# A quarter of each entry of x fetched a second time as 32-wide squares and transposed on VectorE

### Which function is being tuned?

```python
x = x + ffn(lora(x, A, B, ids), W, bias, gate_w, in_scale, out_scale)   # x: 8 x 512 x 2048, f32

def lora(x, A, B, ids):                       # rank 16, 8 adapters, one per entry of the batch
    Bx = einsum('bni,bri->bnr', x, B[ids])
    return einsum('bnr,bor->bno', Bx, A[ids])

def ffn(x, W, bias, gate_w, in_scale, out_scale):   # here x is what lora returned
    routing = softmax(x @ gate_w.T)           # 8 ways
    return x * (routing @ in_scale) @ sign(W).T * (routing @ out_scale) + bias
```

### What does the change do?

The last four of an entry's 16 chunks are no longer transposed by TensorE. SyncE fetches that quarter of x (1 MB) once more, in four transfers of 32 partitions with runs of 512 bytes, in an order in which 32x32 squares turned by VectorE give the transposed chunks (feature `n*128 + c*32 + i` on partition `n*32 + i`). The rows of B for these chunks are permuted alike, once, at the start. TensorE has 12 chunks of transposes an entry, ScalarE 12 copies, VectorE four new operations, in slots 0 to 3. The slots of the remaining transposes are packed, the last `product_x` moves from slot 7 to 6 and the tile fold with it. GpSimd's last bias block waits for its load alone. In the first loads the squares stand where the last block of x of entry 0 stood, and that block is loaded behind the last weights, ahead of the bias.

```diff
+    x_sq = x.rearrange("b (g j) (q n c) -> b q n j g c", j=SQ, q=Q, n=CQ)
+        xd = sb("x_squares", [P, S // SQ, CQ, SQ], F32)
...
-        FIRST = {1: 5, 2: 7, 3: 9, 4: 11, 5: 13, 6: 15, 11: 16, 12: 17, 13: 18, 15: 19}
-        SECOND = {0: 4, 1: 6, 2: 8, 3: 10, 4: 12, 5: 14}
+        FIRST = {1: 5, 2: 7, 3: 9, 4: 11, 11: 12, 12: 13, 13: 14, 15: 15}
+        SECOND = {0: 4, 1: 6, 2: 8, 3: 10}
+        SQUARES = {0: 0, 1: 1, 2: 2, 3: 3}
-        GROUP = {1: 0, 3: 1, 5: 2, 7: 3}
-        FOLD = 7
+        GROUP = {1: 0, 3: 1, 5: 2, 6: 3}
+        FOLD = 6
+        SQUARES0 = {11: (0, 1), 12: (2, 3)}
...
+            def load_squares(k):
+                b = sp.value_load(order[0:1, k:k + 1], min_val=0, max_val=NB - 1)
+                if k == 0:
+                    sp.wait_ge(btr_done, Q)
+                else:
+                    sp.wait_ge(bx_done, Q * k)
+                for n in range(CQ):
+                    sp.dma_start(xd[n * SQ:(n + 1) * SQ].rearrange("j g c i -> j g (c i)"),
+                                 x_sq[bass.ds(b, 1), Q - 1, n].rearrange("b j g c -> (b j) g c")).then_inc(xd_in, 16)
...
                 if w in X_LOAD and X_LOAD[w] == Q - 1:
-                    load_x_last(first, 0)
+                    load_squares(0)
...
                 sp.dma_start(xb[:, 1, w % 4, :], w_v[w]).then_inc(w_in[w % 4], 16)
+            load_x_last(first, 0)
             sp.dma_start(biasb[:], bias.rearrange("(a o) -> a o", a=1).broadcast_to([P, O])).then_inc(bias_in, 16)
...
             for q in range(Q - 1):
                 load_x(second, 1, q)
+                if q == 0:
+                    load_squares(1)
...
                         sp.wait_ge(stored[k.par][q], k.half(16, 16))
                         load_x(after, k.par, q)
+                        if q == 1:
+                            load_squares(k.k + 2)
...
-                    pool.wait_ge(xtr_done, k.at(C, C + CQ * (q + 1)))
+                    if q < Q - 1:
+                        pool.wait_ge(xtr_done, k.at(CP, CP + CQ * (q + 1)))
+                    else:
+                        pool.wait_ge(x_in[1 - k.par][q], 2 * k.half(16, 16 + 16 * k.par))
                     add_bias(1 - k.par, q)
...
+            act.wait_ge(b_in, 16)
+            nc.scalar.activation(bperm.rearrange("p (c n i) -> p c n i", c=CQ, n=CQ),
+                                 brows[:, CP * P:C * P].rearrange("p (n c i) -> p c n i", n=CQ, c=CQ), ACT.Copy).then_inc(bperm_ok, 1)
...
+            def turn_squares(e, c):
+                if c == 0:
+                    dve.wait_ge(xd_in, 16 * CQ * (e + 1))
+                V.transpose(xd[:, :, c, :], xd[:, :, c, :]).then_inc(xd_ok, 1)
...
                     for op in second:
                         softmax(nxt, op)
+                    if ahead and s in SQUARES:
+                        turn_squares(k.k + 1, SQUARES[s])
...
+            def product_x(e, grp):
+                if grp < Q - 1:
+                    pe.wait_ge(xT_ok, CP * e + CQ * (grp + 1))
+                else:
+                    pe.wait_ge(xd_ok, CQ * (e + 1))
                 for jj in range(CQ):
+                    c = grp * CQ + jj
+                    chunk = xT[:, (CP * e + c) % XTB].rearrange("p t n -> p (t n)") if c < CP else xd[:, :, jj, :]
+                    i = mm(psA[jj * CT:(jj + 1) * CT, :], bcur[:, e % 2, c, :], chunk, start=(grp == 0), stop=(grp == Q - 1))
```

More of the change, by code:

```diff
@@ L45, in adaln_ffn @@
     XTB = 8
+    CP = C - CQ
+    SQ = 32
     assert CQ * CT == P and BW <= CT and XTB == 2 * CQ
@@ L82, in adaln_ffn @@
         xT = sb("x_T", [P, XTB, T, P], F32)
+        xd = sb("x_squares", [P, S // SQ, CQ, SQ], F32)
+        bperm = xd[:].rearrange("p g c i -> p (g c i)")[:, 0:QW]
         biasb = sb("bias_rows", [P, O], F32)
@@ L201, in adaln_ffn @@
         xT_ok = sem("xT_ok")
+        bperm_ok = sem("bperm_ok")
+        xd_in = sem("xd_in")
+        xd_ok = sem("xd_ok")
         bx_done = sem("bx_done")
@@ L222, in adaln_ffn @@
         block = ctx.enter_context(nc.Block())
-        FIRST = {1: 5, 2: 7, 3: 9, 4: 11, 5: 13, 6: 15, 11: 16, 12: 17, 13: 18, 15: 19}
-        SECOND = {0: 4, 1: 6, 2: 8, 3: 10, 4: 12, 5: 14}
-        assert sorted([*FIRST.values(), *SECOND.values()]) == list(range(CQ, C + CQ))
-        GROUP = {1: 0, 3: 1, 5: 2, 7: 3}
-        FOLD = 7
+        FIRST = {1: 5, 2: 7, 3: 9, 4: 11, 11: 12, 12: 13, 13: 14, 15: 15}
+        SECOND = {0: 4, 1: 6, 2: 8, 3: 10}
+        assert sorted([*FIRST.values(), *SECOND.values()]) == list(range(CQ, CP + CQ))
+        SQUARES = {0: 0, 1: 1, 2: 2, 3: 3}
+        GROUP = {1: 0, 3: 1, 5: 2, 6: 3}
+        FOLD = 6
         TAKE = FOLD + 1
@@ L268, in unit @@
             u = table.get(s)
-            return None if u is None or not (ahead if u < C else ahead2) else u
+            return None if u is None or not (ahead if u < CP else ahead2) else u
         class Step:
@@ L466, in _ @@
             for q in range(Q):
-                pool.wait_ge(xtr_done, CQ * (q + 1))
+                if q < Q - 1:
+                    pool.wait_ge(xtr_done, CQ * (q + 1))
+                else:
+                    pool.wait_ge(x_in[0][q], 32)
                 add_bias(0, q)
@@ L531, in g_high, with evac_x @@
                 nc.scalar.activation(g[:, par, 0, grp * CQ:(grp + 1) * CQ, :], gtmp[:, grp % 2], ACT.Copy).then_inc(ghigh_ok, 1)
[L533 to L537, removed]
+            def evac_x(e, u):
+                act.wait_ge(xtr_done, CP * e + u + 1)
+                if CP * e + u >= XTB:
+                    was_e, was = divmod(CP * e + u - XTB, CP)
+                    act.wait_ge(bx_done, Q * was_e + was // CQ + 1)
+                nc.scalar.activation(xT[:, (CP * e + u) % XTB], psT[:, u % 2, :].rearrange("p (t n) -> p t n", t=T), ACT.Copy).then_inc(xT_ok, 1)
             def evac_m(par, q, src=psM[:]):
@@ L566, in evac_x0 @@
                 for u in chunks:
-                    evac_x(u, u + 1, u // CQ - 1 if u >= XTB else None)
+                    evac_x(0, u)
             def first_high(n):
@@ L605, in _ @@
             sign_w(10)
-            evac_x0(12, 13)
             sign_w(11)
             sign_w(12)
-            evac_x0(14, 15)
             first_high(Q + 2)
@@ L618, in _ @@
             evac_m0(2)
-            evac_x(C, C + 1, Q)
-            evac_x(C + 1, C + 2, Q)
+            evac_x(1, 0)
+            evac_x(1, 1)
             nc.scalar.activation(scaled[0:1, 0, 0:1], ident[0:1, 0:1], ACT.Copy).then_inc(oscale_ok, 1)
@@ L625, in _ @@
             evac_m0(Q - 1)
-            for u in (C + 2, C + 3):
-                evac_x(u, u + 1, Q)
+            for u in (2, 3):
+                evac_x(1, u)
             def body(k, ahead, ahead2):
@@ L636, in body @@
                     if u is not None:
-                        evac_x(u, k.at(C, C + u + 1), k.at(Q, Q + u // CQ - 1))
+                        evac_x(k.k + 1, u)
                     if ahead and s == PTR:
@@ L829, in softmax @@
                     parts(2, rd).then_inc(rp_ok, 1)
+            def turn_squares(e, c):
+                if c == 0:
+                    dve.wait_ge(xd_in, 16 * CQ * (e + 1))
+                V.transpose(xd[:, :, c, :], xd[:, :, c, :]).then_inc(xd_ok, 1)
             for w in range(3, WT):
                 evac_w(w)
+                if w in SQUARES0:
+                    for c in SQUARES0[w]:
+                        turn_squares(0, c)
                 if w == 6:
@@ L879, in transpose_x @@
                 if loaded is not None:
-                    pe.wait_ge(x_in[par][u // CQ], 2 * loaded if u // CQ == Q - 1 else loaded)
+                    pe.wait_ge(x_in[par][u // CQ], loaded)
                 if free is not None:
@@ L886, in transpose_x @@
                 i.then_inc(xtr_done, 1)
-            def product_x(grp, par, ready):
-                pe.wait_ge(xT_ok, ready)
+            def product_x(e, grp):
+                if grp < Q - 1:
+                    pe.wait_ge(xT_ok, CP * e + CQ * (grp + 1))
+                else:
+                    pe.wait_ge(xd_ok, CQ * (e + 1))
                 for jj in range(CQ):
-                    i = mm(psA[jj * CT:(jj + 1) * CT, :], bcur[:, par, grp * CQ + jj, :],
-                           xT[:, (grp * CQ + jj) % XTB].rearrange("p t n -> p (t n)"), start=(grp == 0), stop=(grp == Q - 1))
+                    c = grp * CQ + jj
+                    chunk = xT[:, (CP * e + c) % XTB].rearrange("p t n -> p (t n)") if c < CP else xd[:, :, jj, :]
+                    i = mm(psA[jj * CT:(jj + 1) * CT, :], bcur[:, e % 2, c, :], chunk, start=(grp == 0), stop=(grp == Q - 1))
                 i.then_inc(bx_done, 1)
@@ L947, in _ @@
             for c in range(C):
-                i = nc.tensor.transpose(psB[c // CQ][:, (c % CQ) * P:(c % CQ + 1) * P], brows[:, c * P:(c + 1) * P],
-                                        ident[:])
+                if c == CP:
+                    pe.wait_ge(bperm_ok, 1)
```

(26 more changed lines are left out.)

### What did one profiled run look like?

One profiled execution on the slowest core, in us unless ns is written; L12 is line 12 of the kernel. 1 busy time (PEld: TensorE's weight loads), 2 busy tenths in 40 slices (PEclk: granted clock), 3 DMA queues, 4 the chain that ended last, 5 costly groups with the idle time before them and its releaser, 6 DMA issues.

```text
span 405.3 us, 6183 instructions
## 1 busy us (share of the span) xinstructions
PE 378.3 (93%) x1982; PEld 199.0 (49%) x1982; DVE 211.7 (52%) x407; ACT 212.6 (52%) x354; POOL 249.4 (62%) x241
## 2 busy tenths in 40 slices
PE   0869999999999999999999999999999999999894
PEld 0746555554544445554555445455555455454341
DVE  5532324256952255356952354356942454456995
ACT  0667886465843334465844334466834234465452
POOL 3342024999999333199899342299899241299263
PEclk9979999999999999999999999999999999999999
DMA  7999996906866253456865253356776254453457
GB/s 204 415 409 413 409 424 200 376 2 225 293 202 218 103 203 114 151 157 232 288 212 205 105 207 122 141 174 235 267 218 202 101 207 147 144 173 140 179 213 255
DMA packets 41198, 87.99 MB, mean 217 GB/s; under 512 B 4938, under 2 KB 6090, under 8 KB 38858
## 3 DMA queue, kind: packets, MB, share of 16 engines
q1 hardware_dynamic: 41162, 87.53, 60.8%
HBM read 53.67 MB, written 33.55 MB: 215 GB/s over the span
## 4 chain that ended last, share of the span: by engine, by line
PE 82%; DMA 7%; ACT 4%; issue 3%; SPq 2%; DVE 1%; ACTq 0%; DVEq 0%
PE ps_m L907 24%; PE ps_pre L1082 23%; PE ps_x_T L884 13%; PE ps_p_T L893 8%; PE ps_oscale L1080 6%; DMA x_rows<-in_L_ffn_weight_dram 4%; PE ps_pre L907 3%; ACT scaled L647 2%; DMA x_rows<-in_x_dram 2%; PE ps_p_T L901 2%; DMA out_dram<-x_rows 1%; PE ps_oscale L926 1%; SPq L325 1%; PE ps_pre L926 1%; ACT x_T L537 1%
## 5 line engine op out<-in xcount | busy, mean ns | idle before, releaser
L463 POOL TENSOR_TENSOR x_rows<-x_rows,bias_rows 128x512 f32<-128x512 f32 x128 | 158.0, 1272 | 10.9 <-DMA bias_rows<-in_L_ffn_bias_dram 10.9
L861 DVE TENSOR_TENSOR ps_pre<-ps_pre,scaled 128x512 f32<-128x512 f32 x120 | 83.6, 697 | 137.0 <-ACT scaled L647 104.0
L1082 PE MATMUL ps_pre<-m_rows,p_T 128*128 128x512 f32 x256 | 130.9, 592 | 0.4 <-DVE x_rows L852 0.4
L537 ACT ACTIVATE x_T<-ps_x_T 128x512 f32<-128x512 f32 x128 | 74.9, 597 | 96.5 <-PE ps_x_T L884 96.2
L907 PE MATMUL ps_m<-sign_w_T,g_parts 128*128 128x512 fp8e4 x448 | 104.5, 380 | 0.7 <-ACT scaled L647 0.7
L647 ACT ACTIVATE scaled<-ps_oscale 128x512 f32<-128x512 f32 x120 | 71.4, 595 | 36.5 <-PE ps_oscale L1080 36.4
L884 PEld LDWEIGHTS ps_x_T<-ident,x_rows 128*128 128x128 f32 x512 | 61.2, 143 | 55.6 <-issue 32.8
L852 DVE TENSOR_TENSOR x_rows<-ps_pre,x_rows 128x512 f32<-128x512 f32 x120 | 82.8, 690 | 3.2
L489 POOL TENSOR_TENSOR g_parts<-g_full,g_parts 128x512 f16<-128x512 f32 x24 | 27.8, 1159 | 85.1 <-ACT g_parts L531 85.1
L884 PE MATMUL ps_x_T<-ident,x_rows 128*128 128x128 f32 x512 | 77.3, 280 | 0.8 <-DMA x_rows<-in_x_dram 0.4
L907 PEld LDWEIGHTS ps_m<-sign_w_T,g_parts 128*128 128x128 f16 x448 | 42.7, 98 | 59.2 <-issue 16.7
(11 more groups left out here) (111 smaller groups left out, 176.2 us busy)
## 6 DMA issues: line engine op xcount, KB each, us to landing
x_rows<-in_x_dram SPq DMA_DIRECT2D x24, 1024.0 KB, 5.4
out_dram<-x_rows SPq DMA_DIRECT2D x24, 1024.0 KB, 4.2
x_rows<-in_L_ffn_weight_dram SPq DMA_DIRECT2D x16, 1024.0 KB, 10.8
x_rows<-in_x_dram SPq DMA_DIRECT2D x16, 512.0 KB, 4.9
out_dram<-x_rows SPq DMA_DIRECT2D x14, 512.0 KB, 6.3
a_cols<-in_L_cond_A_dram SPq DMA_DIRECT2D x1, 1024.0 KB, 6.0
m_rows<-in_L_cond_B_dram SPq DMA_DIRECT2D x1, 1024.0 KB, 7.0
bias_rows<-in_L_ffn_bias_dram SPq DMA_DIRECT2D x1, 1024.0 KB, 9.9
```

The source lines that it names most:

```text
L463: nc.gpsimd.tensor_tensor(xs, xs, biasb[:, q * QW:(q + 1) * QW], ALU.add).then_inc(xbias_ok, 1)
L537: nc.scalar.activation(xT[:, u % XTB], psT[:, u % 2, :].rearrange("p (t n) -> p t n", t=T), ACT.Copy).then_inc(xT_ok, 1)
L861: V.tensor_tensor(to, pre, by, ALU.mult).then_inc(mul_done, 1)
L1082: mm(psPre[:, bank(k, s)], pT[:, k.par, t, :], m[:, sl], start=True, stop=True).then_inc(pre_done, 1)
```

### How long did it take before?

| | |
|---|---|
| median of 3 runs (lowest to highest) | 406.68 us (406.62 to 407.17) |
| profiled execution, its span | 407.09 us, 405.3 us |
| busy of the span: PE, DVE, ACT, POOL | 93%, 52%, 52%, 62% |
| chain of waits: TensorE transposes of x / all PE / DMA | 13% / 82% / 7% |
| DMA, 40 to 60 us | share 1.02 of 16 engines, 414 GB/s |
| POOL busy, 180 to 200 us / 240 to 260 us | 19.64 us / 5.16 us of 20 |
| PE busy, the same | 19.46 us / 19.76 us |

### Did it help?

The kernel now needs 5.0% more time.

The changed kernel takes 427.25 us (median of 4 runs, 425.32 to 428.44) against 406.65 us before (median of 4 as well): a ratio of 1.0497, 95% interval 1.0478 to 1.0515, so about 20.6 us slower. The prediction was 404.0 us.

The account below looks back on a forecast made before the run. TensorE was taken to bound nearly every slot (PE 93% busy, 82% of the chain of waits). 406.7 - 6.9 gained + 2.6 for the bias + 1.5 for the shared queue = 403.9 us; predicted 404.0 us, range 400.0 to 408.5.

Parts of the forecast that it names:

- four chunks of transposes are worth 1.74 us an entry, 12.2 us in all: TensorE's chain: two chunks take 0.87 us, so four fewer save 1.74 us an entry, 12.2 us over seven entries.
- VectorE has room for four operations of about 0.69 us an entry: VectorE: four added operations, each estimated like an add of the same size, 0.69 us, fit because it is 52% busy.
- GpSimd keeps entries 2 and 4 from gaining more than 0.5 us together: Entries keeping their adapter: GpSimd works without a gap and is not cut, so entries 2 and 4 gain about 0.5 us together.
- one megabyte ahead of the bias costs 2.6 us: Start: one megabyte more on saturated DMA at 414 GB/s delays GpSimd's bias work 2.6 us, carried to entry 0's end.
- sharing the queue with block 2 costs 1.5 us in all: Squares share the queue with block 2's store and load, whose landing TensorE already awaits (0.40 us); taken as 1.5 us.
- the strongest way to be slower is half the rate of the 512-byte runs: 512-byte runs at half rate: bias 5 us late, each adapter change 2 us more, about 409 us; slower overall 0.25.

### Why was the prediction wrong?

**The main cause.** The changed kernel is 20.6 us slower because the second fetch of x stands in the one queue of transfers ahead of data that TensorE needs as soon as it lands. With the fetch left out (the squares filled with ones once) and the rest of the change kept, the kernel took 401.0 us instead of 427.3: the transfers cost 26 us, all else gains 5.8 us. The losses stand in two places: 6.8 us at the start, where weights queue behind the first squares (the 1 MB of x fetched again), and 6.5, 7.9 and 9.0 us in entries 1, 3 and 5, where the store of column block 2 and the load that waits for it queue behind the squares. Of these 30.2 us a little stays even without the fetch (0.4 and 1.9 us in entries 3 and 5), because the faster TensorE then waits for x by itself. With the squares issued behind the load of block 2 instead of ahead of it, TensorE's waits for x fell from 18.8 to 1.8 us.

**That four chunks of transposes are worth 1.74 us an entry, 12.2 us in all: right.** Between slots 4 and 8 the entries gained 1.5 to 1.7 us each, 11.2 us in all.

**That VectorE has room for four operations of about 0.69 us an entry: right.** They took 0.70 us each. In the changed kernel TensorE waited 0.3 us for them in all. With the turns put into slots 3 to 6 instead of 0 to 3 it waited 11.2 us for them: the room was in the first slots, where TensorE is busy with transposes, not in the average of 52%.

**That GpSimd keeps entries 2 and 4 from gaining more than 0.5 us together: wrong.** They gained 1.3 and 1.4 us from slot 0 to slot 15. I had taken the 0.6 us between GpSimd's work and ScalarE's copy of it for the room on TensorE's path. The copy did come to wait for GpSimd (2.1 us in all), but what it copies is for the entry after next, and little of that wait reached TensorE: entries 2 and 4 lost 0.2 and 0.1 us between slots 8 and 15.

**That one megabyte ahead of the bias costs 2.6 us: mis-sized, and by another road.** (At the 414 GB/s that I took it from, it would be 2.5 us.) The first slot came 6.8 us late. The bias did come 6.9 us later, but the chain of waits at the start runs through the weights behind the squares: ScalarE waited 5.66 us for one, TensorE 5.12 us for ScalarE, and its next matmuls ran at the lower clock. With the squares landing on all 128 partitions in long runs the start was only 1.8 us late.

**That sharing the queue with block 2 costs 1.5 us in all: this is the step that failed.** It measured 23.4 us. The profile before showed TensorE waiting 0.40 us for block 2 in entry 1. I cited that, but it says that this path had no slack left, so that all of a delay would become idle time; I priced it as if some of it would be hidden. Entries 3 and 5, which had not waited before, lost even more. Packets ran in order of issue, so the store of block 2 waited for the whole of the squares, and the load waited for the store: in entry 1 9.62 us from issue to issue instead of 6.06. Behind each of the three idle stretches (4.49 to 6.70 us) matmuls ran at the lower clock, in entry 1 for another 2 us. The rate of the squares (216 GB/s, 5 us for a megabyte, not 2.6) is the smaller part here: with the squares landing on all 128 partitions in runs of 2,048 bytes, the three entries still lost 20.1 us between slots 2 and 4.

**That the strongest way to be slower is half the rate of the 512-byte runs: right in the rate, wrong in its reason and its price.** The rate was about half, but runs of 2,048 bytes in the same four transfers took 426.8 us and moved 207 GB/s. What the slow ones share is that each lands on 32 partitions: on all 128 the time was 420.9 us with long runs and 419.4 us with short ones. The Trainium skill, "SBUF — State Buffer", section "Door 1: The DMA port swizzle", says that bandwidth depends on how many of the 16 ports of SBUF the partitions reach, that partitions 0 to 31 reach 8 of them, and gives some 218 GB/s as the limit there. The measured 216 and 207 GB/s agree. I priced the delay at each new adapter at 2 us; it was 6.5 to 9.0, and most of that stays at full rate.

**What is open.** Rate alone does not mend it (420.9 us), nor does moving the squares one block earlier (422.7 us: the wait moved to block 1). Behind block 2 the wait for x fell from 18.8 to 1.8 us, but there the turns came too late for the last product and the kernel took 422.4 us. Whether full rate, that place and turns in slots with room would together beat the kernel before was not tried, nor was issuing the squares from another engine than SyncE.

### What carries over to other kernels?

Before adding a transfer to a queue that also holds a store and a load that waits for it, look for the reader of that load: if its row already shows it waiting, however little, the new transfer is paid in full, and again in the clock behind the idle time. Here its place cost more than its rate: full rate gave back 6 to 8 of 26 us. Price a transfer by its own shape, the partitions it lands on before the length of its runs, and take the rate from a transfer of that shape. When the place of work on an engine moves, check its room in those slots, not in the average over the kernel.

### What did the runs show of the hardware?

Four transfers of 256 KB, each on 32 partitions, moved a megabyte at 207 to 216 GB/s whether in runs of 512 or of 2,048 bytes; on 128 partitions in runs of 2,048 bytes it ran among the weights with the whole stream at 409 GB/s, and in runs of 512 bytes at 370 GB/s there and at 296 GB/s in a stretch of the squares alone. A packet of 512 bytes took 45.3 ns on average in the one form and 30.0 ns in the other. The Trainium skill, "DMA: Bandwidth & Descriptors", section "Specifications", gives 512 bytes as the least transfer for line rate. Here runs of 512 bytes, by themselves at 296 GB/s, stayed a quarter below the 401 GB/s of an ordinary store. The packets of SyncE's transfers ran in the order of issue, a store behind a load that had nothing to do with it. Behind an idle stretch of 4.49 us TensorE ran at the lower of its two clocks (1.2 GHz; mean granted clock 0.62 from 131 to 138 us), and ten matmuls took 4.34 us instead of 2.33.
